# Expert layer of a token tower: the preparation of its last two input chunks in smaller pieces, some of them on GpSimd

## The chip, the cores and the metric

One NeuronCore of a Trainium2 chip runs the kernel. TensorE (PE), VectorE (DVE), ScalarE (ACT), GpSimd (POOL) and SyncE (SP) each work through their own instruction list and wait for one another by semaphores. The metric is the device time of one execution in microseconds. Shorter is better.

## What is computed

The kernel computes a small two-layer language tower for 2048 tokens of width 64: an embedding, a Mamba block, a tree of experts, an attention with 8 heads, and a layer of 16 experts of which each token uses two. The change touches the last of them, and ends of the attention ahead of it:

```python
def _L1_ffn_ref(x, gate_w, gate_b, w1, b1, w2, b2, gamma, beta):
    gate_logits = x @ gate_w + gate_b                      # 16 experts
    topk_vals, topk_idx = jax.lax.top_k(gate_logits, K)    # K = 2
    topk_w = jax.nn.softmax(topk_vals, axis=-1)
    h = jax.nn.relu(jnp.einsum('bsh,ehf->bsef', x, w1) + b1)
    expert_out = jnp.einsum('bsef,efh->bseh', h, w2) + b2
    sel = jnp.take_along_axis(expert_out, topk_idx[:, :, :, None], axis=2)
    moe = jnp.sum(topk_w[..., None] * sel, axis=2)
    y = x + moe
    mu = jnp.mean(y, axis=-1, keepdims=True)
    var = jnp.var(y, axis=-1, keepdims=True)
    return (y - mu) / jnp.sqrt(var + EPS) * gamma + beta
...
h = h + _L1_attn_ref(_layernorm(h, axis=-1), ...)
h = h + _L1_ffn_ref(_layernorm(h, axis=-1), ...)
```

## The kernel before

The 2048 tokens are 16 tiles of 128, and four of them make a chunk of 512 columns. Every engine's list is written out by hand, so the place of a step in the Python loops is its place in the list.

**Attention** walks through 320 steps (`NS_ALL`), one for each block of keys of a pair of head and query chunk. In a step PE makes scores (L1126, L1127), ACT two exponentials of them (L1514, L1515), POOL a remainder `plo` (L758), and PE, four steps later (`LAG_V`), multiplies them with the values (L1146, L1148). Six steps behind a pair's last one PE projects the head (L1158) and DVE adds it to the residual `h3` (L2038). Up to head 7 PE also makes the scores for the row maxima (L1102); DVE takes the maxima (L2008) and copies the turned ones (`max_row`, L2022), for which the pair's first scores wait.

**The expert layer** takes, in each of four chunks, 16 experts. A chunk is prepared so: `variance` and `normalise` (layer normalisation of `h3` into `xn`, with a square root of ACT between them, `ln_std`), `turn_inputs` (PE, L1181), `inputs_hi` (ACT, L1489) and `inputs_lo` (DVE, L2057 and L2058), which split the turned inputs in two parts. Then come `gate_logits` (PE, L1187), `top_values` and `top_places` (DVE: the two best experts and their numbers), an exponential of ACT, `gate_weights` (DVE: softmax weights, compared with the expert numbers, into `ge`), `gate_parts` (DVE: three bfloat16 parts of `ge` in `g3`, a view of the tile `wqk`, L2105 and L2108), `turn_gates` (PE, L1193), and `gates_bf16` (DVE, L2119). `EARLY` are chunks 0 and 1, `THIRD` chunk 2, `FOURTH` chunk 3, `LATE` both of the last. EARLY is prepared at attention's end; THIRD is normalised there, FOURTH between the experts of chunk 0, and the gates of LATE between those of chunk 1.

For each expert PE runs `up` (two matmuls L1253, and L1258, which spreads the expert's gate over the partitions), ACT a relu (L1573), DVE the product with the gate (L2217, into PSUM for even experts and into SBUF for odd ones), ACT or POOL a rounded copy (L1560, L819), DVE (even) or POOL (odd, L826) the remainder, and six experts later (`LAG`) PE runs `down` (L1267). PE runs at most two experts ahead of the relu and the product. Ahead of the first `down` of a chunk stands the bias matmul (L1291). In each chunk after the first, PE turns the sum of the chunk before (`finish`, L1275), DVE adds it, and POOL and DVE do the final normalisation in pieces (`centre`, `chunk_variance`, `scale_chunk`, `shift_chunk`).

Steps between experts are placed by conditions on `(c, e)`, chunk and expert: a step at (0, 7) stands behind expert 7 of chunk 0.

## Time and profile before

| | us |
|---|---|
| median of 3 runs | 989.33 |
| lowest and highest | 987.83, 989.48 |
| profiled execution | 992.57 |
| its span | 990.9 |
| PE busy in the span | 793.3 (80%) |
| DVE busy | 720.7 (73%) |
| POOL busy | 637.5 (64%) |
| ACT busy | 597.6 (60%) |

The mean granted TensorE clock is 0.898. The profile is of one execution, 3.2 us longer than the median of the runs. Times in it count from the first instruction. A line names the engine, the source line, what is written and read (several tiles of the kernel share one name where they share memory: `qk` holds the split operands, `arena` and `late` many work tiles, `wqk` the gate parts), the shape, and the idle time ahead of it with the engine that ended it. Attention ends near 870 us and the experts run from 878 to 981 us.

### The profile page before, as it was taken

What the parts mean: (1) busy time and instruction counts of PE and PEld (TensorE: products, weight loads), DVE (VectorE), ACT (ScalarE), POOL (GpSimd) and SP (SyncE); (2) the same over time, 40 slices, a digit from 0 to 9 for tenths busy, and PEclk for the clock granted to TensorE, in tenths of its full rate; (3) what the DMA queues carried; (4) which work ended last, traced back from release to release, by engine and by line L of the source; (5) the groups of instructions that cost most, each with busy time, mean ns of one, the idle gap of its engine ahead of it and who ended that gap; (6) DMA issues with size and microseconds to landing.
All of it is one profiled execution on the core that took longest, in us unless ns stands there. A gap on an engine that the chain in (4) does not pass through costs nothing.

```text
span 990.9 us, 13251 instructions
## 1 busy us (share of the span) xinstructions
PE 793.3 (80%) x3815; PEld 553.6 (56%) x3816; DVE 720.7 (73%) x1455; ACT 597.6 (60%) x1176; POOL 637.5 (64%) x601
## 2 busy tenths in 40 slices
PE   1648887853359994579999999999999999888896
PEld 1212222223259984356777777677777777655564
DVE  5368999986925546758777777777878787577885
ACT  3446666643514433446777778777777786756783
POOL 7105666620676626146989888888889897844585
PEclk9977999977568985579999999999999998978998
DMA  3600000029010001000000000000000000000000
GB/s 26 142 0 1 0 1 1 0 39 156 15 63 12 17 11 27 0 1 1 1 1 1 1 1 1 1 1 1 1 1 1 1 1 1 1 1 0 1 6 17
DMA packets 32268, 13.75 MB, mean 14 GB/s; under 512 B 27266, under 2 KB 30471, under 8 KB 32202
## 3 DMA queue, kind: packets, MB, share of 16 engines
q1 hardware_dynamic: 30666, 11.30, 5.8%
q0 software_dynamic: 1536, 1.67, 1.3%
q8 instruction: 29, 0.48, 0.2%
q14 instruction: 37, 0.30, 0.1%
HBM read 9.53 MB, written 3.44 MB: 13 GB/s over the span
## 4 chain that ended last, share of the span: by engine, by line
PE 52%; DVE 18%; POOL 12%; ACT 10%; issue 6%; DMA 2%; POOLq 0%; SPq 0%; ACTq 0%; DVEq 0%
POOL arena L682 8%; PE ps L1102 6%; PE ps L1034 5%; PE ps L1126 5%; PE ps L1146 5%; PE ps L1127 5%; PE ps L1148 5%; ACT late L1400 3%; PE ps L1253 3%; PE ps L1158 3%; PE ps L1015 3%; PE ps L1267 2%; DVE mx L2008 2%; POOL slots_x L712 2%; ACT arena L1515 2%
## 5 line engine op out<-in xcount | busy, mean ns | idle before, releaser
L758 POOL TENSOR_TENSOR plo<-arena,phi 128x512 fp32r<-128x512 f32 (+1 forms) x320 | 362.8, 1134 | 85.5 <-ACT arena L1515 50.2
L1514 ACT ACTIVATE phi<-ps 128x512 fp32r<-128x512 f32 (+1 forms) x320 | 173.3, 541 | 114.9 <-PE ps L1127 62.9
L2008 DVE TENSOR_REDUCE mx<-ps 128x1 f32<-128x512 f32 (+2 forms) x320 | 188.7, 608 | 52.4 <-PE ps L1102 46.1
L1515 ACT ACTIVATE arena<-ps 128x512 f32<-128x512 f32 (+1 forms) x320 | 172.4, 539 | 0.0
L682 POOL TENSOR_TENSOR arena<-arena,late 128x512 f32<-128x512 f32 x64 | 81.1, 1268 | 97.3 <-DVE arena L1752 65.7
L1102 PE MATMUL ps<-qk 128*128 128x512 f32 (+2 forms) x320 | 123.2, 403 | 9.0 <-DVE mx L2008 7.1
L1146 PE MATMUL ps<-phi,vx 128*128 128x512 f32 (+1 forms) x320 | 126.9, 397 | 2.9 <-issue 2.9
L1126 PE MATMUL ps<-qk 128*128 128x512 f32 (+1 forms) x320 | 122.2, 382 | 5.3 <-ACT arena L1515 3.1
L1148 PE MATMUL ps<-plo,vx 128*128 128x512 f32 (+1 forms) x320 | 118.7, 371 | 1.0 <-POOL plo L758 0.9
L1127 PE MATMUL ps<-qk 128*128 128x512 f32 (+1 forms) x320 | 118.4, 370 | 0.0
L933 PE MATMUL ps<-arena,ident 128*128 128x512 f32 x128 | 72.1, 645 | 22.0 <-POOL arena L682 21.9
L1752 DVE TENSOR_TENSOR_SCAN arena<-ps,arena 128x512 f32<-128x512 f32 x64 | 80.7, 1262 | 0.0
L1102 PEld LDWEIGHTS ps<-qk 128*128 128x128 f32 x320 | 61.7, 199 | 25.4 <-DVE mx L2008 13.4
L1126 PEld LDWEIGHTS ps<-qk 128*128 128x128 f32 x320 | 61.8, 193 | 20.9 <-ACT arena L1515 10.3
L1146 PEld LDWEIGHTS ps<-phi,vx 128*128 128x128 f32 x320 | 62.7, 196 | 12.2 <-issue 3.6
L1148 PEld LDWEIGHTS ps<-plo,vx 128*128 128x128 f32 x320 | 61.6, 192 | 11.4 <-POOL plo L758 2.9
L1127 PEld LDWEIGHTS ps<-qk 128*128 128x128 f32 x320 | 61.6, 192 | 9.1
L1400 ACT ACTIVATE late<-ps 128x512 f32<-128x512 f32 x64 | 38.2, 597 | 43.1 <-POOL arena L682 43.1
L725 POOL TENSOR_TENSOR arena<-arena 128x768 f32 (+1 forms) x32 | 46.4, 1474 | 25.4 <-PE ps L1015 21.1
L826 POOL TENSOR_TENSOR qk<-arena,qk 128x512 fp32r<-128x512 f32 x32 | 41.4, 1292 | 32.8 <-ACT qk L1560 28.2
L1267 PE MATMUL ps<-qk 128*128 128x512 f32 x128 | 54.3, 513 | 2.1 <-POOL qk L826 2.1
L2006 DVE TENSOR_TENSOR ps<-ps,mask_q 128x128 f32<-128x128 f32 x128 | 37.4, 292 | 23.8 <-PE ps L1102 22.8
(366 smaller groups left out, 1584.3 us busy)
## 6 DMA issues: line engine op xcount, KB each, us to landing
w2a_raw<-in_L_ffn_w2s SPq DMA_DIRECT2D x7, 512.0 KB, 8.3
w<-in_L_ffn_w SPq DMA_DIRECT2D x3, 512.0 KB
slots_x<-arena SPq DMA_DIRECT2D x4, 304.0 KB, 3.2
arena<-slots_x SPq DMA_DIRECT2D x1, 912.0 KB, 4.7
w2a_raw<-in_L_ffn_w2s SPq DMA_DIRECT2D x2, 256.0 KB, 6.0
slots_y<-sq SPq DMA_DIRECT2D x4, 128.0 KB, 2.4
slots_y<-xn SPq DMA_DIRECT2D x4, 128.0 KB, 2.4
out_h<-xn SPq DMA_DIRECT2D x4, 128.0 KB, 2.0
```

Of the source, the lines that this page charges most:

```text
L682: pool.tensor_tensor(hc[:, g % 4, :], hs[:, g % DS, :], c_sb[:, g % 2, :], ALU.mult).then_inc(s_hc, 1)
L758: pool.tensor_tensor(plo[:, g % RING, lo:BANK], pt[:, g % RING, lo:BANK], phi[:, g % RING, lo:BANK].bitcast(F32), ALU.subtract).then_inc(s ...
L1102: m = pe.matmul(ps[:, g % 3, 0:w], q1[:, h % 2, q0:q0 + P], k1[:, jc * BANK:jc * BANK + w], start=True, stop=True)
L1126: pe.matmul(ps[:, bank, lo:BANK], k1[:, k * P:(k + 1) * P], q1[:, h % 2, qs], start=True, stop=False)
L1127: m = pe.matmul(ps[:, bank, lo:BANK], k2[:, k * P:(k + 1) * P], q2[:, h % 2, qs], start=False, stop=k < 4 * ic)
L1146: pe.matmul(ps[:, bank, lo:BANK], vx[:, k, :], phi[:, g % RING, lo:BANK], start=(k == 0), stop=False)
L1148: pe.matmul(ps[:, bank, lo:BANK], vx[:, k, :], plo[:, g % RING, lo:BANK], start=False, stop=last)\
L1267: m = pe.matmul(ps[:, 4 + c % 2, :], w2p[:, w, :, :].rearrange("p k e -> p (k e)"), hp[k][:, w % HR, :], start=False, stop=(w == NE - 1 an ...
L1514: act.activation(phi[:, g % RING, lo:BANK], ps[:, 3 + g % 2, lo:BANK], ACT.Exp)
L1515: act.activation(pt[:, g % RING, lo:BANK], ps[:, 3 + g % 2, lo:BANK], ACT.Exp).then_inc(s_ex, 1)
L1752: dve.tensor_tensor_scan(hs[:, k, :], ps[:, 4 + g % 2, :], dbu[:, g % 2, :], hs[:, k, BANK - 1:BANK] if c else 0.0, ALU.mult, ALU.add).the ...
L2008: dve.tensor_reduce(mx[:, n % 2, r, jc:jc + 1], ps[:, g % 3, 0:w], AX_X, ALU.max).then_inc(s_mxd, 1)
```

## The change

The change moves steps of DVE, ACT and PE to other places, splits the preparation of the last two chunks by chunk, and gives parts of it to POOL.

1. The clearing of `g3` and the addition that makes `ident2` move from attention step 303 to step 61.
2. The square root of EARLY moves from ACT step 307 to 306, turning EARLY's inputs from PE step 310 to 309, their ACT copies from 311 to 310, EARLY's logits from PE step 315 to 313, EARLY's gates are turned at PE step 322 instead of 323, and the exponential comes at ACT step 318 instead of 320. DVE picks EARLY's experts ahead of THIRD's variance instead of behind it, and casts chunk 0's turned gates ahead of THIRD's normalisation.
3. FOURTH's normalisation is done in pieces: mean on DVE ahead of the experts, centring and squares on POOL at (0, 1), variance on DVE at (0, 4), reciprocal at (0, 6), scaling on POOL at (0, 5).
4. THIRD gets logits at (0, 1), picks at (0, 2) and (0, 4), its exponential at (0, 6), comparisons and weights on DVE at (0, 8), products and sum on POOL at (0, 9), bfloat16 parts on POOL at (0, 11). FOURTH gets the same in chunk 1, with its exponential at (1, 6).
5. The table of the square root comes back behind (1, 9) instead of (1, 10), the shift of the residual on POOL moves from (0, 13) to (1, 1), and POOL waits for its own remainder behind every odd expert but the last. FOURTH's gates are turned at (2, 2) instead of (2, 1) and cast at (2, 4) instead of (2, 2).

The number of operations on the data stays, but for the halves of what was done on both late chunks at once. The core of the diff:

```diff
+            def centre_fourth():
+                pool.wait_ge(s_cm, 1)
+                st.did(pool.tensor_tensor(cen[:, FOURTH, :], h3[:, FOURTH, :], wide_tile(0, FOURTH), ALU.add))
+                st.after()
+                pool.tensor_tensor(sq[:, FOURTH, :], cen[:, FOURTH, :], cen[:, FOURTH, :], ALU.mult).then_inc(s_cq, 1)
+                pool.wait_ge(s_cq, 1)
+            def scale_fourth():
+                pool.wait_ge(s_cr, 1)
+                pool.tensor_tensor(xn[:, FOURTH, :], cen[:, FOURTH, :], wide_tile(4, FOURTH), ALU.mult).then_inc(s_xn, 1)
+            def gates_by_tile(tiles, n):
+                pool.wait_ge(s_tw, n)
+                for j, d in ((0, ge), (1, ge2)):
+                    st.did(pool.tensor_tensor(d[:, tiles, :], d[:, tiles, :],
+                                              tw[:, j, tiles].unsqueeze(2).to_broadcast([P, TPC, NE]), ALU.mult))
+                    st.after()
+                st.did(pool.tensor_tensor(ge[:, tiles, :], ge[:, tiles, :], ge2[:, tiles, :], ALU.add))
+            def gates_split(tiles, n):
+                rest = ge
+                for k in range(3):
+                    gk = g3[:, tiles, 32 * k:32 * k + NE]
+                    m = pool.tensor_copy(gk, rest[:, tiles, :])
+                    if k < 2:
+                        st.did(m)
+                        st.after()
+                        st.did(pool.tensor_tensor(ge2[:, tiles, :], rest[:, tiles, :], gk, ALU.subtract))
+                    rest = ge2
+                m.then_inc(s_g, 1)
...
-                if (c, e) in ((0, 13), (1, 5), (2, 1), (2, 9)) or (c and e == 13) or (c >= 2 and e in (5, 7)):
+                if e in (1, 3, 5, 7, 9, 11, 13):
                     pool.wait_ge(s_hlp, g // 2 + 1)
...
-                if step == NS_ALL + LAG_V - 1:
+                if step == NS_ALL + 2:
                     pe.wait_ge(s_g, 1)
...
+                    if (c, e) == (0, 1):
+                        pe.wait_ge(s_xtm, 3)
+                        gate_logits(THIRD, 5)
-                    if (c, e) == (0, 13):
+                    if (c, e) == (0, 11):
                         pe.wait_ge(s_xn, 11)
+                        pe.wait_ge(s_lgc, 2)
                         turn_inputs(3)
...
-                    if (c, e) == (1, 7):
-                        act.wait_ge(s_d, 2)
-                        act.activation(tw[:, 1, LATE], tw[:, 0, LATE], ACT.Exp).then_inc(s_e, 1)
+                    if (c, e) == (0, 6):
+                        act.wait_ge(s_d, 2)
+                        act.activation(tw[:, 1, THIRD], tw[:, 0, THIRD], ACT.Exp).then_inc(s_e, 1)
+                    if (c, e) == (1, 6):
+                        act.wait_ge(s_d, 3)
+                        act.activation(tw[:, 1, FOURTH], tw[:, 0, FOURTH], ACT.Exp).then_inc(s_e, 1)
...
+            def gates_for_gpsimd(tiles, n):
+                io = iota_e[:, :].unsqueeze(1).to_broadcast([P, TPC, NE])
+                st.after()
+                for j, d in ((0, ge), (1, ge2)):
+                    st.did(dve.tensor_tensor(d[:, tiles, :], io, topf[:, tiles, j:j + 1].to_broadcast([P, TPC, NE]), ALU.is_equal))
+                gate_weights(tiles, n)
+                st.after()
+                dve.sem_inc(s_tw, 1)
...
-                    if (c, e) == (0, 7):
-                        dve.wait_ge(s_hd, NU)
-                        variance(h3, FOURTH)
-                    if (c, e) == (0, 11):
-                        normalise(xn, 12, FOURTH)
-                    if (c, e) == (0, 15):
+                    if (c, e) == (0, 2):
+                        top_values(THIRD, 5, 2)
+                    if (c, e) == (0, 4):
+                        fourth_variance()
+                        top_places(THIRD)
+                    if (c, e) == (0, 6):
+                        dve.wait_ge(s_std, 13)
+                        dve.reciprocal(stat[:, 4, FOURTH], stat[:, 3, FOURTH]).then_inc(s_cr, 1)
+                    if (c, e) == (0, 8):
+                        gates_for_gpsimd(THIRD, 2)
+                    if (c, e) == (0, 14):
                         inputs_lo(3)
...
                     if (c, e) == (1, 8):
-                        gate_weights(LATE, 2)
-                    if (c, e) == (1, 11):
-                        gate_parts(LATE)
+                        gates_for_gpsimd(FOURTH, 3)
```

PE from the last steps of attention to the second expert, before (line numbers in these pieces are each kernel's own; L1193 turns gates, L1181 turns the third chunk's inputs, L1253 and L1258 are `up`):

```order
L1148 MATMUL ps<-plo,vx 128x256
L1146 MATMUL ps<-phi,vx 128x128
L1148 MATMUL ps<-plo,vx 128x128
L1193 MATMUL ps<-identb,wqk 96x128 x8
L1181 MATMUL ps<-ident,xn 64x128 x4
L1158 MATMUL ps<-wu,ot 128x65 x4
L1253 MATMUL ps<-qk 128x512 x2
```

and after, where L1241 turns gates, L1194 and L1196 are the values, and L1235 makes logits:

```order
L1196 MATMUL ps<-plo,vx 128x256
L1241 MATMUL ps<-identb,wqk 96x128 x8
L1194 MATMUL ps<-phi,vx 128x128
L1196 MATMUL ps<-plo,vx 128x128
L1229 MATMUL ps<-ident,xn 64x128 x4
L1206 MATMUL ps<-wu,ot 128x65 x4
L1301 MATMUL ps<-qk 128x512 x2
L1306 MATMUL ps<-late,sel 128x512
L1301 MATMUL ps<-qk 128x512 x2
L1306 MATMUL ps<-late,sel 128x512
L1235 MATMUL ps<-gw,xt 128x16 x4
```

The turned gates stand ahead of the last values step, and four logits matmuls behind expert 1.

DVE in chunk 0, before, from expert 6 on (L2217 is the product, L2178 the remainder, L1609 to L1619 the variance):

```order
L2217 TENSOR_TENSOR ps<-arena,ps 128x512
L2217 TENSOR_TENSOR arena<-arena,ps 128x512
L2178 TENSOR_TENSOR qk<-ps,qk 128x512
L1609 TENSOR_REDUCE stat<-late 128x4
L1611 TENSOR_SCALAR stat<-stat 128x4
L1613 TENSOR_TENSOR cen<-late,stat 128x256
L1615 TENSOR_TENSOR sq<-cen 128x256
L1617 TENSOR_REDUCE stat<-sq 128x4
L1619 TENSOR_SCALAR stat<-stat 128x4
L2217 TENSOR_TENSOR ps<-arena,ps 128x512
```

and after, from expert 4 on (L2296 is the product, L2257 the remainder):

```order
L2296 TENSOR_TENSOR ps<-arena,ps 128x512
L2186 TENSOR_REDUCE stat<-sq 128x4
L2188 TENSOR_SCALAR stat<-stat 128x4
L2130 MAX_INDEX topi<-top,lg 128x8 x4
L2131 TENSOR_TENSOR tw<-top 128x4
L2134 CAST topf<-topi 128x8
L2296 TENSOR_TENSOR arena<-arena,ps 128x512
L2257 TENSOR_TENSOR qk<-ps,qk 128x512
L2296 TENSOR_TENSOR ps<-arena,ps 128x512
L2313 RECIPROCAL stat<-stat 128x4
L2296 TENSOR_TENSOR arena<-arena,ps 128x512
L2257 TENSOR_TENSOR qk<-ps,qk 128x512
```

The six operations of the variance are gone; two of them stand behind expert 4, with the places of the best two experts.

POOL in chunk 0, before (L826 and L819 are the remainder and the copy of odd experts):

```order
L826 TENSOR_TENSOR qk<-arena,qk 128x512
L819 CAST qk<-arena 128x512
L826 TENSOR_TENSOR qk<-arena,qk 128x512 x2
L819 CAST qk<-arena 128x512
L826 TENSOR_TENSOR qk<-arena,qk 128x512 x2
L819 CAST qk<-arena 128x512
L826 TENSOR_TENSOR qk<-arena,qk 128x512 x2
L775 TENSOR_TENSOR late<-late,betb 128x768
L819 CAST qk<-arena 128x512
```

and after, from expert 7 on (L862 and L855):

```order
L862 TENSOR_TENSOR qk<-arena,qk 128x512 x2
L795 TENSOR_TENSOR ge<-ge,tw 128x64 x2
L798 TENSOR_TENSOR ge<-ge 128x64
L855 CAST qk<-arena 128x512
L862 TENSOR_TENSOR qk<-arena,qk 128x512
L805 CAST wqk<-ge 128x4x16
L809 TENSOR_TENSOR ge<-ge,wqk 128x64
L805 CAST wqk<-ge 128x4x16
L809 TENSOR_TENSOR ge<-ge,wqk 128x64
L805 CAST wqk<-ge 128x4x16
L862 TENSOR_TENSOR qk<-arena,qk 128x512
L855 CAST qk<-arena 128x512
```

Eight operations on the gates stand behind experts 9 and 11, and the wide shift of the residual has left the chunk.

## Rows read from the trace of the kernel before

**Rows 1.** PE's waits, 846 to 936 us: total us, times, longest us.
```profile
PE ps L1193 <- DVEq L2111: 5.7, 2, 3.3
...
PE ps L1126 <- ACT arena L1515: 3.1, 2, 2.3
...
PE ps L1258 <- DVE ps L2217: 2.6, 2, 2.4
...
PE ps L1258 <- DVE arena L2217: 1.2, 1, 1.2
...
PE ps L1253 <- ACT arena L1573: 0.7, 1, 0.7
```

**Rows 2.** Busy time by stretch: us, PE, PEld, DVE, ACT, POOL, clock, DMA, GB/s.
```profile
878.20:883.20 5.00, 4.99 (x12) 2.66 (x13) 3.27 (x7) 3.01 (x5) 0.00 (x0) 0.50 0.00 0
...
950.00:970.00 20.00, 19.91 (x89) 13.26 (x88) 16.39 (x30) 16.43 (x30) 16.15 (x18) 1.00 0.03 7
```

**Rows 3.** PE in order of time: start us, us, line, operation, count, [idle before].
```profile
518.41 0.40 PE L1126 MATMUL ps<-qk 128*128 128x512 f32 x1
...
853.42 1.81 PE L1158 MATMUL ps<-wu,ot 128*128 128x65 f32 x8
...
855.02 1.67 PE L1181 MATMUL ps<-ident,xn 128*64 128x128 f32 x8
...
862.69 1.85 PE L1187 MATMUL ps<-gw,xt 128*128 128x16 f32 x16
...
874.06 1.09 PE L1193 MATMUL ps<-identb,wqk 128*96 128x128 bf16 x8 [3.34 <-DVEq L2111]
...
879.20 0.65 PE L1258 MATMUL ps<-late,sel 96*128 96x512 bf16 x1
...
902.98 0.39 PE L1258 MATMUL ps<-late,sel 96*128 96x512 bf16 x1
...
935.07 0.39 PE L1258 MATMUL ps<-late,sel 96*128 96x512 bf16 x1
...
936.23 0.39 PE L1258 MATMUL ps<-late,sel 96*128 96x512 bf16 x1
```

**Rows 4.** ACT in order of time.
```profile
847.71 1.28 ACT L1327 ACT_TABLE_LOAD   x1
...
858.53 1.07 ACT L1489 ACTIVATE qk<-ps 64x512 fp32r<-64x512 f32 x2
```

**Rows 5.** DVE in order of time.
```profile
517.22 0.68 DVE L2022 CAST qk<-ps 2x512 fp32r<-2x512 f32 x1
...
842.47 0.70 DVE L2149 MEMSET wqk<- 128x768 uint32 x1 [0.23 <-issue]
...
873.72 0.23 DVE L2105 CAST wqk<-ge 128x128 bf16<-128x128 f32 x1
...
885.35 0.69 DVE L2217 TENSOR_TENSOR ps<-arena,ps 128x512 f32<-128x512 f32 x1
...
885.95 0.68 DVE L2217 TENSOR_TENSOR arena<-arena,ps 128x512 f32<-128x512 f32 x1
...
890.32 0.41 DVE L1609 TENSOR_REDUCE stat<-late 128x4 f32<-128x256 f32 x1
...
927.96 1.38 DVE L2108 TENSOR_TENSOR ge<-ge,wqk 128x128 f32<-128x128 f32 x1
...
929.63 0.29 DVE L2108 TENSOR_TENSOR ge<-ge,wqk 128x128 f32<-128x128 f32 x1
```

**Rows 6.** POOL's groups by form: busy us, mean ns of one, idle before.
```profile
L826 POOL TENSOR_TENSOR qk<-arena,qk 128x512 fp32r<-128x512 f32 x32 | 41.4, 1292 | 32.8 <-ACT qk L1560 28.2 <-PE ps L1267 3.2
...
L819 POOL CAST qk<-arena 128x512 fp32r<-128x512 f32 x16 | 9.8, 612 | 6.9 <-DVE arena L2217 6.4 <-POOL xt L782 0.2
...
L793 POOL TENSOR_TENSOR cen<-xn,stat 128x256 f32<-128x256 f32 x3 | 1.8, 613 | 0.2
...
L701 POOL TENSOR_TENSOR arena<-arena 128x16 f32<-128x16 f32 x1 | 0.2, 249 | 0.0
```

More of the change, by code:

```diff
@@ L1216, in _ @@
                     n_projected += 1
-                if step == 310:
+                if step == 309:
                     pe.wait_ge(s_we, N_WE)
@@ L2111, in gate_parts, with fourth_mean, fourth_variance @@
                 dve.sem_inc(s_g, 1)
-            def gates(tiles, n):
-                gate_weights(tiles, n)
-                gate_parts(tiles)
+            def gates_for_gpsimd(tiles, n):
+                io = iota_e[:, :].unsqueeze(1).to_broadcast([P, TPC, NE])
+                st.after()
+                for j, d in ((0, ge), (1, ge2)):
+                    st.did(dve.tensor_tensor(d[:, tiles, :], io, topf[:, tiles, j:j + 1].to_broadcast([P, TPC, NE]), ALU.is_equal))
+                gate_weights(tiles, n)
+                st.after()
+                dve.sem_inc(s_tw, 1)
+            def fourth_mean():
+                dve.wait_ge(s_hd, NU)
+                st.did(dve.tensor_reduce(stat[:, 0, FOURTH], h3[:, FOURTH, :], AX_X, ALU.add))
+                st.after()
+                dve.tensor_scalar(stat[:, 0, FOURTH], stat[:, 0, FOURTH], -1.0 / E, None, ALU.mult).then_inc(s_cm, 1)
+            def fourth_variance():
+                dve.wait_ge(s_cq, 1)
+                st.did(dve.tensor_reduce(stat[:, 1, FOURTH], sq[:, FOURTH, :], AX_X, ALU.add))
+                st.after()
+                dve.tensor_scalar(stat[:, 2, FOURTH], stat[:, 1, FOURTH], 1.0 / E, EPS, ALU.mult, ALU.add).then_inc(s_var, 1)
             def gates_bf16(c):
@@ L2145, in _ @@
                     weights_lo(W_LO.index(step))
-                if step == 303:
+                if step == 61:
                     dve.wait_ge(s_vw, 5)
@@ L2152, in _ @@
                     dve.sem_inc(s_id2, 1)
+                if step == 303:
                     dve.wait_ge(s_hd, NU - 2)
```

81 lines of the change are left out of this document (48 added, 33 removed).

## The prediction

> **What bounds the kernel now.** I read the slices of the page first: TensorE (PE) is 90% busy or more from the middle of attention on, and dips only between 850 and 935 us, where the expert layer starts. So the change is worth what it takes out of that stretch, and the next view is who PE waited for in it. Five lines hold 13.3 us [rows 1]: 5.7 us in two waits, the longer of 3.3, for the gate parts that VectorE (DVE) writes (L2111 releases L1193), 3.1 us for exponentials, 2.6 + 1.2 us for DVE's product of an expert (L2217), 0.7 us for a relu. Idle is not the whole price. The stretch table shows the granted clock at 0.50 in 878.2 to 883.2, some us behind the wait that ends at 874.06; in 950 to 970, where no such wait stands, it is 1.00 and PE is busy 19.91 of 20 us [rows 2]. 0.50 is the 1.2 GHz level; one 512-column matmul of L1258 takes 0.65 us at it (879.20) and 0.39 at 2.4 GHz [rows 3].
>
> The third view is PE's order of time. L1258 runs once an expert, so its starts are a ruler: an undisturbed expert is 1.16 us (935.07 to 936.23), the first chunk's 16 experts last 879.20 to 902.98 = 23.8 us and the second chunk's 902.98 to 935.07 = 32.1 us [rows 3], against 16 x 1.16 = 18.6 plus that chunk's single matmul groups. Chunks 2 and 3 run near that floor, so the change can win in the lead-in and in chunks 0 and 1 only.
>
> Ahead of it the chain is: ScalarE (ACT) loads the square-root table (847.71) and then the exponential's again, PE turns inputs (855.02), ACT copies them at 858.53, and DVE then works almost without a pause to the last gate part at 873.72 [rows 3 to 5].
>
> **Part 1, the memset and ident2 (step 303 to step 61).** They leave DVE at 842 us, where ACT's tables and not DVE set the end, and stand now in mid attention. The memset is 0.70 us [rows 5]; the addition behind it, 64 columns, I put at 0.45. They go ahead of the copy of the row maxima (L2022, 517.22 to 517.90), on which the next unit's scores wait; those start at 518.41 [rows 3, 5]. So 1.15 us less the 0.5 us of slack is **+0.6 us** (bounds 0 and 1.2). If the slack is larger it costs nothing.
>
> **Part 2, the lead-in.** The square root moves from ACT step 307 to 306, the turned inputs from PE step 310 to 309. Before, PE waits 2.3 us, the longest of its waits for L1515 [rows 1], for the exponential behind both loads of 1.28 us; the copy `ot` stands between the loads too. After, that copy is behind them, PE goes on some 1.5 us earlier, and the transposes no longer stand behind the projection of 1.81 us (853.42) [rows 3]. That puts them at 851.8 instead of 855.02, 3.2 us (1.5 + 1.8) earlier, and ACT's copies, which wait for one exponential less, at about 855.0 instead of 858.53: 3.5 us. DVE's run from there to the last gate part holds the same instructions as before, since the third chunk's sums still stand ahead of the weights; only the picks now come before the sums. The logits, moved to step 313, do not quite keep up: three steps of 1 us behind the projection PE reaches them near 859.0, they take 1.85 us (862.69), and DVE is ready for them near 860.2, so it waits 0.7 us. The turned gates start 3.5 - 0.7 = 2.8 us earlier, near 871.2.
>
> From there to the first expert the new order is longer. DVE's cast of chunk 0's turned gates, 512 columns, which I price as a DVE operation of L2217's width (0.69), now stands ahead of the third chunk's normalisation, and waits for four of the turns; PE's last values step (about 0.6 us) stands behind the turns. From the turned gates to the first L1258 it was 874.06 to 879.20 = 5.1 us; I make it 5.9. Net **-2.0 us** (bounds -3.5, if the order costs nothing, and 0, if DVE is held up for 2 us). What then comes last is what did before: the split input of chunk 2.
>
> **Part 3, chunk 0.** Removed from DVE: the fourth chunk's variance in one block of 3.1 us after expert 7, from 890.32 on [rows 5], behind which PE idles 2.4 us [rows 1] and then runs some us at the low clock. In its place the mean goes where DVE waits for the first relu, 0.6 us go behind expert 4, and GpSimd (POOL) gets three 128x256 operations of 0.61 us. Added to DVE: the third chunk's picks, 0.5 us behind expert 2 and 1.0 behind expert 4, and 1.2 us behind expert 8 (comparisons and weights, each half as wide as the rows of before). The input split (two of about 0.69) stays. Of 5.1 us before, 5.0 are there after, but in five pieces instead of three. An insert costs nothing up to about 1.2 us behind an even expert (the product is due two experts on), so the pair behind expert 4, 1.6 us, loses some 0.5. The added table load behind expert 6 is 1.28 us [rows 4], and ahead of it ACT has the copy of hidden 5 to do, which waits for the delayed product 5: relu 7 comes some 2 us late, PE loses 1.0 to 1.5. Logits of the third chunk: 8 small matmuls, 0.6 to 1.0 us at the low clock. From the first expert at t, product 7 ends at about t + 13.7, and nine more experts at 1.16, one 0.4 us group of transposes and 0.3 of small waits put expert 0 of chunk 1 22.4 us behind expert 0: **-1.4 us**. The floor is DVE's own: 24 operations at 0.60 apart (885.35, 885.95) = 14.4, + 5.0, + 1.0 to the first product = 20.4.
>
> **Part 4, chunk 1.** Removed: a wait for the split of the fourth chunk's inputs (now made behind expert 14, two experts ahead of its use); DVE's weights of both late chunks behind expert 8, which cost PE 1.2 us [rows 1]; and the parts behind expert 11, 1.38 us of them in one operation (927.96) that takes 0.29 at 929.63 [rows 5]. For those PE idled 2.4 us (5.7 less 3.3, [rows 1]) and then ran at the low clock to 935. DVE keeps 0.5, 1.0, 1.2, 1.05 and 0.68 us, each behind an even expert. Floor of PE: 18.6, + 0.9 for the bias matmul, + 0.9 for turning the sum, + 0.6 for logits, + 0.3 for turned gates = 21.3. Left are the square-root table behind expert 9, which cost 0.7 us before [rows 1], and 0.8 for DVE operations held up as at 927.96. 22.8 instead of 32.1: **-9.3 us**.
>
> POOL carries what DVE lost. No row has its 128x64 forms; the neighbours are 0.25 us (128x16) and 0.61 (128x256) [rows 6]. I take 0.33, nearer the small one in size, and 0.08 between dependents. Eight pieces a chunk are 3.3 us, gaps included. The hidden parts are 8 x 1.29 + 4 x 0.61 [rows 6] + gaps = 13.2 us a chunk as before. Chunk 1 adds both residual shifts (1024 columns, at 0.61 for 256: 2.4) and the centring (1.3): 20.2 us of 22.8. Chunk 0 has 18.5 of 22.4. Followed piece by piece, the last hidden part of chunk 1 ends about 1 us ahead of its down matmul, so POOL's work stays hidden, barely.
>
> **Part 5, chunk 2.** The last gates are cast behind expert 4 instead of 2, behind a reciprocal, and must be there for the bias matmul of expert 6: **+0.3 us** (0 to 0.6). The tail is untouched; the wait for `chunk_ready` is long satisfied.
>
> **The sum.** 0.6 - 2.0 - 1.4 - 9.3 + 0.3 = -11.8 us. The profiled execution took 992.57 us (span 990.9), the median of the runs is 989.33, 3.2 less. So 980.8 for a profiled execution like it, and 989.33 - 11.8 = **977.5 us** as the median.
>
> **A rule weighed.** The row first: the subtraction ge<-ge,wqk takes 1.38 us at 927.96 and 0.29 at 929.63 [rows 5], and the excess is of the size of one POOL operation of 1.29 us [rows 6]. The Trainium skill (SBUF — State Buffer, "Who interferes with whom") says that a VectorE operation with two SBUF inputs is blocked for the whole of a GpSimd operation that reads SBUF. By that rule, which speaks against giving POOL more work, the trace agrees, and it stands beside the first rival.
>
> **Rivals.** (a) DVE's groups are held up. Four groups (behind experts 4 and 8 of both chunks) contain operations on SBUF alone, beside a POOL that is now busier. If each loses half of a 1.29 us operation or more, 4 x 0.65 to 0.9, less the 0.8 counted, is about +2.3: **979.8**. For: the row above. Against: most of the groups are picks and weights of a few columns, over before a second POOL operation starts. (b) POOL becomes the bound: at 0.61 us a piece, chunk 1 would hold 22.5 us against 22.8 and the slack of 1 us at its end is gone; with chunk 0's part, about +4: **981.5**. (c) The pieces fit better than I think: chunk 0 at its 20.4 us floor and chunk 1 at 21.5: -3.3, **974.2**. (d) Slower than before: POOL's small pieces are dear. To eat 11.8 us and the slack of 2.6 + 3.9 us, 16 pieces must cost 1.15 us more each, about 1.5 us instead of 0.33; at 1.9 us the time would be **996**. Against: 256 columns cost 0.61 [rows 6]. (e) The early pieces don't do what they say, the next wait (logits, table) takes the place of each removed one, and the time stays within 0.2% of 989.3: the two L2217 lines and the second L1193 wait of [rows 1] would have to come back under other releasers: **989**.
>
> **Chances.** Forecast (975.2 to 979) 0.45, (a) 0.17, (b) 0.14, (c) 0.18, (d) 0.03, (e) 0.03. The cases (a) to (c) all lie below 987.4. A difference of 0.2%, about 2 us, is what a measurement here can tell from none. Faster 0.95, same 0.02, slower 0.03. The range takes in (a), (b) and (c) with part 2's bounds: 972.5 to 982.5; what is left out is (d), (e) and the far ends.
>
> **What would show it.** PE's waits from 846 to the end of chunk 1: no line on gate parts over 2 us but the one ahead of the first expert (about 2.5 us), none on the input split in chunk 1. First L1258 near 877, its first 16 experts 22.4 us apart, the next 16 22.8, the clock 1.00 in chunk 1. POOL's 128x64 pieces at 0.3 us. At step 64 of attention a wait of about 0.6 us on DVE. I am wrong if PE waits for POOL in chunk 1, if the low clock comes back there, or if relu 7 of chunk 0 is not late.

## The result, and the profile after

| | before | after |
|---|---|---|
| median of 8 runs | 990.08 | 984.18 |
| lowest and highest | 987.83, 992.90 | 979.98, 985.92 |
| profiled execution, its span | 992.57, 990.9 | 984.36, 982.6 |
| mean granted clock | 0.898 | 0.905 |

The ratio is 0.9933, interval [0.9912, 0.9953]: 6.6 us are gained (4.7 to 8.7) where 11.8 were forecast. The sign was right, but 984.18 lies outside the range of 972.5 to 982.5.

PE's waits from 840 to 970 us in the changed kernel (total us, times, longest us) answer to [rows 1]:

```profile
PE ps L1241 <- DVEq L2167: 2.7, 1, 2.7
PE ps L1174 <- ACT arena L1569: 2.5, 1, 2.5
PE ps L1306 <- DVE arena L2296: 2.3, 4, 1.2
...
PE ps L1301 <- ACT arena L1628: 0.7, 1, 0.7
...
PE ps L1301 <- DVE qk L2116: 0.6, 1, 0.6
PE ps L1301 <- DVE late L2192: 0.4, 1, 0.4
```

One wait for gate parts is left where there were two (L1241), and the 2.4 us wait for an even product, which stood behind the fourth chunk's variance, is gone. The wait for an odd expert's product (L2296 into `arena`) is not new, but it has grown: 2.3 us in four waits, the longest of 1.2 and now in chunk 0, where before there was one, of 1.2 us, in chunk 1. PE in order of time, to be laid beside [rows 3]; L1306 is the ruler here:

```profile
512.91 0.40 PE L1159 MATMUL ps<-nident_r,mhl 128*2 128x128 f32 x4 [0.70 <-DVE late L2096]
...
516.99 0.50 PE L1174 MATMUL ps<-qk 128*128 128x512 f32 x1 [0.61 <-DVE qk L2080]
...
534.58 0.50 PE L1150 MATMUL ps<-qk 128*128 128x512 f32 x1 [0.20 <-DVE mx L2066]
...
839.24 0.40 PE L1159 MATMUL ps<-nident_r,mhl 128*2 128x128 f32 x4 [0.88 <-DVE late L2096]
...
870.72 0.75 PE L1241 MATMUL ps<-identb,wqk 128*96 128x128 bf16 x8 [2.65 <-DVEq L2167]
...
876.78 0.65 PE L1306 MATMUL ps<-late,sel 96*128 96x512 bf16 x1
...
878.53 1.73 PE L1235 MATMUL ps<-gw,xt 128*128 128x16 f32 x8
...
895.41 0.39 PE L1306 MATMUL ps<-late,sel 96*128 96x512 bf16 x1 [1.23 <-DVE arena L2296]
...
901.66 0.39 PE L1306 MATMUL ps<-late,sel 96*128 96x512 bf16 x1
...
925.64 0.39 PE L1306 MATMUL ps<-late,sel 96*128 96x512 bf16 x1
```

The kernel before has the same marks of attention at these times:

```profile
515.11 0.40 PE L1111 MATMUL ps<-nident_r,mhl 128*2 128x128 f32 x4 [0.69 <-DVE late L2038]
...
534.82 0.50 PE L1102 MATMUL ps<-qk 128*128 128x512 f32 x1 [0.17 <-DVE mx L2008]
...
841.12 0.41 PE L1111 MATMUL ps<-nident_r,mhl 128*2 128x128 f32 x4 [0.91 <-DVE late L2038]
```

They cut both spans into the same pieces, so the change can be followed piece by piece (us):

| piece | before | after | difference | forecast |
|---|---|---|---|---|
| start to 512.91 (515.11) | 515.1 | 512.9 | -2.2 | 0 |
| the early memset, to 534.58 (534.82) | 19.7 | 21.7 | +2.0 | +0.6 |
| attention, to 839.24 (841.12) | 306.3 | 304.7 | -1.6 | 0 |
| lead-in, to the first L1306 (L1258) | 38.1 | 37.5 | -0.5 | -2.0 |
| chunk 0 | 23.8 | 24.9 | +1.1 | -1.4 |
| chunk 1 | 32.1 | 24.0 | -8.1 | -9.3 |
| chunks 2 and 3, tail | 55.8 | 57.0 | +1.2 | +0.3 |

Two rows hold 3.8 us, and no edit stands in them. There the instructions are the same and the clock differs: the mean granted clock of 450 to 500 us is 0.97 before and 1.00 after, and of 800 to 840 us 0.91 and 0.96. How much this can be shows the first row: in the profiles of all kernels of this document that mark falls between 507.7 us (clock up to it 0.87) and 515.1 (0.84), though nothing was edited ahead of it. So a piece says more than a span. The other five rows sum to -4.4 before rounding, the profiled spans differ by 8.3, and the runs say 6.6. Chunk 1 is what made the kernel faster. Every other piece gave less than was forecast, or took something back.

VectorE (DVE) in order of time, at five places where a tiny operation lasts long, and at one (889.19) where it does not:

```profile
519.09 1.19 DVE L2074 TENSOR_TENSOR mhl<-mx,mhl 128x4 fp32r<-128x4 f32 x1
...
886.54 0.85 DVE L2131 TENSOR_TENSOR tw<-top 128x4 f32<-128x4 f32 x1
...
889.19 0.16 DVE L2313 RECIPROCAL stat<-stat 128x4 f32<-128x4 f32 x1
...
892.73 1.20 DVE L2173 TENSOR_TENSOR ge<-iota_e,topf 128x64 f32<-128x64 f32 x2
...
915.05 1.25 DVE L2138 TENSOR_SCALAR tw<-tw 128x4 f32<-128x4 f32 x1
...
929.42 0.81 DVE L2278 TENSOR_SCALAR stat<-stat 128x4 f32<-128x4 f32 x1
```

And POOL in order of time, what ran beside them:

```profile
518.97 1.29 POOL L757 TENSOR_TENSOR plo<-arena,phi 128x512 fp32r<-128x512 f32 x1 [1.30 <-issue]
...
886.10 1.28 POOL L862 TENSOR_TENSOR qk<-arena,qk 128x512 fp32r<-128x512 f32 x1
...
888.87 1.28 POOL L862 TENSOR_TENSOR qk<-arena,qk 128x512 fp32r<-128x512 f32 x1 [1.49 <-ACT qk L1615]
...
892.43 1.29 POOL L862 TENSOR_TENSOR qk<-arena,qk 128x512 fp32r<-128x512 f32 x1
...
915.00 1.29 POOL L862 TENSOR_TENSOR qk<-arena,qk 128x512 fp32r<-128x512 f32 x1
...
928.91 1.29 POOL L862 TENSOR_TENSOR qk<-arena,qk 128x512 fp32r<-128x512 f32 x1
```

At the four 128x4 operations the ends agree to 0.03 us: 520.28 and 520.26, 887.39 and 887.38, 916.30 and 916.29, 930.23 and 930.20. In other executions or chunks the same operations take 0.14 to 0.17 us. So each of the four waited for the end of a POOL operation, and of the two comparisons of L2173 the first did: 1.07 of the 1.20 us are its own, and it ends at 893.80, POOL's at 893.72. Not every small operation is held: the reciprocal of L2313, 128x4 from SBUF to SBUF like the others, took 0.16 us in the midst of a POOL operation (888.87 to 890.15). These 1.3 us operations were there before; the change moved small DVE operations beside them.

POOL's own pieces, its groups by form (busy us, mean ns of one, idle before):

```profile
L805 POOL CAST wqk<-ge 128x64 bf16<-128x64 f32 x6 | 1.4, 236 | 0.4
L809 POOL TENSOR_TENSOR ge<-ge,wqk 128x64 f32<-128x64 f32 x4 | 1.2, 306 | 0.3
...
L798 POOL TENSOR_TENSOR ge<-ge 128x64 f32<-128x64 f32 x2 | 0.6, 322 | 0.2
```

They are as cheap as estimated (0.24 to 0.32 each, estimated 0.33), and PE waits nowhere in chunks 0 and 1 for POOL.

### The profile page after: what moved, and what is told of

It reads as the page before. It is cut to its first block, busy times and chain, and to the rows that moved or that the text cites. A ratio compares the mean times of both kernels' runs of the same rounds, so it can differ in the third digit from the quotient of the medians.

```text
span 982.6 us, 13287 instructions
## 1 busy us (share of the span) xinstructions
PE 788.1 (80%) x3815; PEld 548.9 (56%) x3816; DVE 721.4 (73%) x1452; ACT 598.7 (61%) x1177; POOL 644.2 (66%) x620
## 3 DMA queue, kind: packets, MB, share of 16 engines
q0 software_dynamic: 1536, 1.67, 1.3%
## 4 chain that ended last, share of the span: by engine, by line
PE 50%; DVE 18%; POOL 13%; ACT 11%; issue 6%; DMA 2%; POOLq 0%; SPq 0%; ACTq 0%; DVEq 0%
POOL arena L681 8%; PE ps L1150 6%; PE ps L1082 5%; PE ps L1174 5%; PE ps L1194 5%; PE ps L1175 5%; PE ps L1196 5%; ACT late L1454 4%; PE ps L1063 3%; PE ps L1206 2%; DVE mx L2066 2%; PE ps L1301 2%; POOL slots_x L711 2%; ACT arena L1569 2%; PE ps L1315 2%
## 5 line engine op out<-in xcount | busy, mean ns | idle before, releaser
L1194 PE MATMUL ps<-phi,vx 128*128 128x512 f32 (+1 forms) x320 | 126.6, 396 | 2.9 <-issue 2.9
L1196 PE MATMUL ps<-plo,vx 128*128 128x512 f32 (+1 forms) x320 | 117.9, 368 | 1.6 <-POOL plo L757 1.5
L981 PE MATMUL ps<-arena,ident 128*128 128x512 f32 x128 | 72.3, 647 | 21.8 <-POOL arena L681 21.7
L1194 PEld LDWEIGHTS ps<-phi,vx 128*128 128x128 f32 x320 | 62.6, 196 | 12.1 <-issue 3.6
L1196 PEld LDWEIGHTS ps<-plo,vx 128*128 128x128 f32 x320 | 61.5, 192 | 12.1 <-POOL plo L757 3.8
L1454 ACT ACTIVATE late<-ps 128x512 f32<-128x512 f32 x64 | 38.2, 596 | 43.0 <-POOL arena L681 42.3
L862 POOL TENSOR_TENSOR qk<-arena,qk 128x512 fp32r<-128x512 f32 x32 | 41.2, 1287 | 23.2 <-ACT qk L1615 20.2
L2064 DVE TENSOR_TENSOR ps<-ps,mask_q 128x128 f32<-128x128 f32 x128 | 37.3, 291 | 22.7 <-PE ps L1150 21.8
L1315 PE MATMUL ps<-qk 128*128 128x512 f32 x128 | 51.6, 490 | 2.2 <-POOL qk L862 2.2
```

What stands on the lines that cost most here:

```text
L1194: pe.matmul(ps[:, bank, lo:BANK], vx[:, k, :], phi[:, g % RING, lo:BANK], start=(k == 0), stop=False)
L1196: pe.matmul(ps[:, bank, lo:BANK], vx[:, k, :], plo[:, g % RING, lo:BANK], start=False, stop=last)\
L1454: act.activation(c_sb[:, g % 2, :], ps[:, 2 + g % 2, :], ACT.Copy).then_inc(s_cc, 1)
```

## The experiments

The last is the kernel before with one edit, the others are the changed kernel with one or more. The first four rows are group 1, the next four group 2, the last three group 3. Each group ran on a chip of its own, together with the kernel before; medians of before were 990.13, 989.73 and 990.25. The changed kernel itself ran in group 1 only, so kernels of groups 2 and 3 are set against it by their ratios; where intervals overlap, the runs alone don't tell two kernels apart, and the pieces have to. The other columns are PE's time between the marks of the table above, in one profiled execution of each.

| kernel | median | ratio, interval | memset piece | lead-in | chunk 0 | chunk 1 | chunk 2 |
|---|---|---|---|---|---|---|---|
| changed, again | 984.36 | 0.9940 [0.9923, 0.9957] | 21.7 | 37.5 | 24.9 | 24.0 | 21.5 |
| memset back | 982.44 | 0.9927 [0.9902, 0.9953] | 19.7 | 38.2 | 24.9 | 24.0 | 21.5 |
| lead-in back | 987.26 | 0.9969 [0.9947, 0.9992] | 21.7 | 38.6 | 24.9 | 24.0 | 21.5 |
| third chunk later | 983.35 | 0.9925 [0.9892, 0.9959] | 21.7 | 36.5 | 21.7 | 24.5 | 21.8 |
| no POOL pieces | 984.16 | 0.9949 [0.9925, 0.9973] | 21.7 | 37.5 | 24.9 | 24.0 | 20.8 |
| no table loads | 982.85 | 0.9927 [0.9899, 0.9956] | 21.7 | 37.5 | 23.8 | 23.3 | 21.5 |
| gates on DVE | 989.84 | 1.0012 [0.9987, 1.0036] | 21.7 | 37.5 | 27.1 | 25.9 | 23.6 |
| later, fourth as a block | 986.37 | 0.9972 [0.9945, 0.9999] | 21.7 | 37.5 | 25.2 | 25.2 | 21.5 |
| memset back and later | 981.03 | 0.9898 [0.9877, 0.9920] | 19.7 | 38.1 | 22.0 | 24.6 | 21.8 |
| logits twice | 984.54 | 0.9943 [0.9925, 0.9962] | 21.7 | 36.4 | 26.6 | 24.0 | 21.5 |
| before, memset early | 991.24 | 1.0013 [1.0000, 1.0026] | 21.7 | 39.9 | 23.5 | 30.9 | 20.7 |

### The changed kernel again

> The changed kernel again, as the base of this job. The trace's bill of the change against the kernel before: attention +0.6 us (step 64), lead-in -0.5, chunk 0 of the experts +1.1 (24.9 instead of 23.8 us), chunk 1 -8.1 (24.0 instead of 32.1), chunks 2, 3 and the tail +1.1: -5.8 in all, near 984. If part of the 8.3 us by which the two profiled spans differ is luck with the low clock inside attention (1.9 us of it lies ahead of every edit but one), the ratio stays at 0.993 to 0.994; if the profile is representative it is 0.9915.

984.36, with every piece of the expert layer within 0.03 us of the first profile. So a piece of the expert layer can be read from one profile, while a time moves with the clock: the twelve runs lie at 982.2 to 982.5 us where the mean granted clock is 0.912 to 0.914 and at 986.3 where it is 0.902.

### Part 1: the memset

```diff
-                if step == 61:
+                if step == 303:
```

> The clearing of g3 and ident2 go back from attention step 61 to 303, nothing else. Theory of the trace: PE's wait of 0.61 us for the copy of the row maxima at step 64 goes, and at 842 us they are covered by ACT's table loads: 0.6 us faster than x0_after. Rival: in attention the time was absorbed by the next wait, and at 842 they delay the variance: 0 to 1 us slower than x0_after.

The median is 1.9 us lower, but the intervals overlap, and the two profiled spans are equal, since attention behind the piece (306.2 us against 304.8) and the lead-in (38.2 against 37.5) stood longer at the low clock in this one. The piece itself decides. PE in order of time with the memset back:

```profile
510.82 0.40 PE L1159 MATMUL ps<-nident_r,mhl 128*2 128x128 f32 x4 [0.70 <-DVE late L2096]
...
528.80 0.33 PE L1150 MATMUL ps<-qk 128*128 128x128 f32 x1 [0.59 <-DVE mx L2066]
530.52 0.50 PE L1150 MATMUL ps<-qk 128*128 128x512 f32 x1 [0.17 <-DVE mx L2066]
```

That is 19.7 us, as in the kernel before, against 21.7. The wait of 0.6 us at 516.99 was forecast and is there. It is not the whole price: DVE comes late to the next maxima, its 128x4 subtraction (L2074) meets a POOL operation and takes 1.19 us instead of 0.16, and behind it PE waits 1.3 us for maxima in three waits (with the memset back 0.8 in two) and 0.3 us for the subtraction's own result. Part 1 alone, put into the kernel before:

> The kernel before with only the memset of g3 and ident2 moved from step 303 to step 61, part 1 alone. Theory A (behind the late copy DVE stays late, and a tiny operation of the maxima is held up by a GpSimd operation that it would have missed): from the step's projection at 515 us to the 128x512 matmul near 535 it takes 21.7 us in place of 19.7, and the run is 2.0 us slower than the kernel before, 992 against 990, ratio 1.002. Theory B (the prediction: only the 0.6 us of one wait): 20.3 us there, and 0.6 us slower, which is within the noise.

510.63 to 532.34 is again 21.7 us, with the same subtraction at 1.20 us, and the median is 991.24 beside 990.25. The interval excludes a gain and reaches down to no difference at all. The piece is clear: 21.7 us in all ten profiles with the memset early, 19.7 in the three others. The 2.0 us hold for the piece; the ratio of the last kernel gives 1.3 (0 to 2.6).

### Part 2: the lead-in

```diff
-                if step == 309:
+                if step == 310:
...
-                if step == NS_ALL + 2:
+                if step == NS_ALL + LAG_V - 1:
...
-                if g == 306:
+                if g == 307:
...
-                    gates_bf16(0)
                     normalise(xn, 11, THIRD)
                     st.after()
                     dve.sem_inc(s_xn, 1)
+                    gates_bf16(0)
```

The other steps of part 2 went back with these.

> Only the lead-in (part 2) goes back to the order of before: square root, turned inputs, logits, exponential, turned gates, picks and casts at their old steps. The prediction priced part 2 at -2.0, so this kernel would be 2.0 us slower than x0_after. The theory from the trace is that part 2 gives 0.5: DVE's run was longer by operations held up beside GpSimd, and the new order of casts costs 0.9. Then this kernel is 0.5 us slower, and its first low-clock stretch, from the turned gates on, is about 10 us instead of 13.

The median is 2.9 us higher, though the intervals overlap, and the piece 1.1 us longer, so part 2 is worth 1 to 3 us. The shorter stretch at the low clock that was expected behind the turned gates did not come: it is 13.7 us, as in the changed kernel. What part 2 is worth in one execution hangs on the clock: with the new lead-in the piece is 36.4 to 38.2 us long in these profiles, with the old one 38.1 (before), 38.6 and 39.9. Of the profiles with the new lead-in, two ran the eight transposes at full clock, the one with the third chunk later and the one with the logits twice, and their piece is 36.4 to 36.5 us. PE there, third chunk later:

```profile
841.52 0.40 PE L1159 MATMUL ps<-nident_r,mhl 128*2 128x128 f32 x4 [0.88 <-DVE late L2096]
...
852.60 1.04 PE L1229 MATMUL ps<-ident,xn 128*64 128x128 f32 x8
```

In the changed kernel the transposes took 1.58 us, the matmuls behind them 0.63 instead of 0.39, and the piece 37.5. Before, the transposes took 1.67 and the projection 1.81 at the low level [rows 3], and the piece 38.1.

The steps can be laid beside each other as times from the last mark of attention (841.12 before, 839.24 after). The transposes start 2.8 us earlier and ACT's copies of them 2.4 (17.4 and 15.0 us behind the mark), the turned gates 1.5, the first expert 0.5.

### Part 3: when the third chunk's gates are made

```diff
-                    if (c, e) == (0, 1):
+                    if (c, e) == (0, 6):
                         pe.wait_ge(s_xtm, 3)
                         gate_logits(THIRD, 5)
...
-                    if (c, e) == (0, 2):
+                    if (c, e) == (0, 8):
                         top_values(THIRD, 5, 2)
...
-                    if (c, e) == (0, 8):
+                    if (c, e) == (0, 12):
                         gates_for_gpsimd(THIRD, 2)
```

The places go to (0, 10), the exponential to (0, 11), POOL's pieces to (0, 13) and (0, 15).

> The third chunk's gate chain stands four to six experts later in chunk 0: logits at (0,6) instead of (0,1), picks at (0,8) and (0,10), exponential at (0,11), comparisons and weights at (0,12), GpSimd's pieces at (0,13) and (0,15). Theory L, the logits: eight narrow matmuls took 1.73 us at the low clock behind expert 1 and kept the clock low for longer; at full clock they take 0.9. The first 16 experts then take 22.5 us instead of 24.9, and the time is 2 us below x0_after. Rival D, VectorE's load: its pieces cost PE the same wherever they stand, the 16 experts stay at 24 or more, and the waits move to experts 10 to 14.

Chunk 0 takes 21.7 us instead of 24.9. The median moves by 1.0 us only, well inside the intervals, and chunks 1 and 2 give back 0.9. The stretch table (us, PE, clock, DMA, GB/s) of 880 to 884 us, first of the changed kernel, then of this one:

```profile
880.00:884.00 4.00, 4.00 (x12) 0.50 0.00 0
```

```profile
880.00:884.00 4.00, 3.87 (x13) 0.93 0.00 0
```

The eight narrow logits matmuls took 1.73 us at (0, 1) and 0.96 at full clock. Without them in the stretch the clock was back at 2.4 GHz 10.2 us after it fell, with them 13.7 (read from stretches of 1 us): 10.2 in all three profiles with the later gates, 13.6 to 13.7 in all seven with one set of logits at (0, 1). But more was moved than the logits. PE waits less in chunk 0, 0.9 us instead of 2.3, and its longest wait there, again for the product behind the comparisons, is 0.7 us:

```profile
898.50 0.39 PE L1306 MATMUL ps<-late,sel 96*128 96x512 bf16 x1 [0.71 <-DVE arena L2296]
```

DVE's comparisons took 0.70 us (at 896.33) instead of 1.20. So of the wait of 1.23 us some 0.5 go with the hold-up, and 0.7 come from the inserted operations themselves. An estimate of the 3.1 us (24.88 less 21.74): 1.3 less waiting, 0.8 for the logits, and the 1.0 that is left for experts that no longer run at the low level.

To see what the logits alone do, they were doubled:

```diff
+                        for t in range(THIRD.start, THIRD.stop):
+                            at = (t - THIRD.start) * NE
+                            pe.matmul(ps[:, 5, at:at + NE], xt[:, t * P:(t + 1) * P], gw[:, :], start=True, stop=True)
                         gate_logits(THIRD, 5)
```

> The changed kernel with the third chunk's logits made twice at (0, 1), the first time for nothing. Theory A (they stand on PE's path at the 1.2 GHz level and the narrow matmuls keep that level going): chunk 0 grows by 1.7 us for the second set and by more if the clock comes back later still, 26.6 to 28 us in place of 24.9, and the run is 1.7 to 3 us slower than the changed kernel. Theory B (PE is ahead of DVE in that stretch, so their time is taken out of waits): chunk 0 grows by less than 0.7 us.

PE in order of time, then the stretch table behind it:

```profile
879.72 1.73 PE L1351 MATMUL ps<-gw,xt 128*128 128x16 f32 x8
881.29 1.87 PE L1235 MATMUL ps<-gw,xt 128*128 128x16 f32 x8
```

```profile
884.00:887.00 3.00, 3.00 (x9) 0.50 0.00 0
887.00:888.00 1.00, 1.00 (x5) 0.78 0.00 0
```

Chunk 0 grew by 1.7 us, the second set in full: PE is the bound here, and nothing hides the logits. The clock came back 17.1 us after its fall, 3.4 later than with one set. That did not lengthen the chunk beyond the 1.7, which is the lower end of theory A, and the median of six runs, 984.54 (ratio 0.9943, against 0.9940), does not show even that. So the logits at this place cost their own time, and hold the low clock for longer; what that second effect costs is not separated by these runs.

The second price is ACT's table. Here the exponential is left out, and a copy stands in its place:

```diff
-                        act.activation(tw[:, 1, THIRD], tw[:, 0, THIRD], ACT.Exp).then_inc(s_e, 1)
+                        act.activation(tw[:, 1, THIRD], tw[:, 0, THIRD], ACT.Copy).then_inc(s_e, 1)
```

The same was done for FOURTH in chunk 1.

> The exponential of the top-two difference of the last two chunks is a copy instead, so ACT loads no exponential table at (0,6) and no square-root table at (1,9). Theory: each load costs PE about 0.7 us (its two waits for L1628 and what follows), so 1.4 us below the changed kernel, 0.7 in each chunk. Rival: both loads fall in time that VectorE's pieces cost anyway, 0.3 us or less.

Chunk 0 is 1.1 and chunk 1 0.7 us shorter; the forecast had 1.0 to 1.5 and 0.7. The median is 1.5 us lower, which the intervals don't tell from none. The relu wait of 0.7 us is gone, but the 1.2 us wait on DVE's product behind expert 8 is still there, 1.35 now. DVE in order of time:

```profile
891.08 0.43 DVE L2173 TENSOR_TENSOR ge<-iota_e,topf 128x64 f32<-128x64 f32 x2
891.44 1.26 DVE L2138 TENSOR_SCALAR tw<-tw 128x4 f32<-128x4 f32 x1
```

The comparisons now fit in 0.43 us, and the next 128x4 operation is held up instead.

### Part 3: the fourth chunk in pieces

On top of the third chunk's later gates, the fourth chunk's normalisation was put back into one block of DVE work behind expert 7, with the inverse behind expert 11 and the steps that hang on them (square root, turned inputs, their split) one to five experts later:

```diff
-                    if (c, e) == (0, 4):
-                        fourth_variance()
+                    if (c, e) == (0, 7):
+                        dve.wait_ge(s_hd, NU)
+                        variance(h3, FOURTH)
```

> As x3_third_later, but the fourth chunk's normalisation is again one block of VectorE behind expert 7 (with the square root at (0,10), the normalisation at (0,11), turned inputs at (0,13)). Theory: PE idles 2.4 us behind expert 9 and then runs at the low clock, chunk 0's 16 experts take 3 us more than in x3_third_later. Rival: the block costs no more than its pieces, 1 us or less.

PE's waits from 876 to 930 us:

```profile
PE ps L1302 <- DVE ps L2290: 2.6, 2, 2.4
...
PE ps L1231 <- DVE qk L2112: 1.1, 1, 1.1
```

The wait of 2.4 us of [rows 1] is back at its old size, and a wait for the input split in chunk 1 is back too (1.1 us; 0.9 in the kernel before). Against the kernel with the later gates alone chunk 0 grows by 3.4 us and chunk 1 by 0.7; the ratios, 0.9972 and 0.9925, point the same way, but their intervals overlap. That the block costs PE about 3 us was expected right, but not how: the low clock behind the wait did not come. The granted clock is 1.00 from 883 to 927 us, where the kernel before had 0.50 from 894 to 897. So the wait by itself is dear enough, and whether the clock falls behind it differs from kernel to kernel.

### Part 4: GpSimd's share

```diff
-                for j, d in ((0, ge), (1, ge2)):
-                    st.did(pool.tensor_tensor(d[:, tiles, :], d[:, tiles, :],
...
-                rest = ge
-                for k in range(3):
...
-                m.then_inc(s_g, 1)
+                pool.sem_inc(s_g, 1)
```

> Leaves out GpSimd's products, sum and bfloat16 parts of the gates of the last two chunks (16 operations of 128x64); semaphores and all else as in the changed kernel. Theory: GpSimd's work is hidden, the time is that of the changed kernel or at most 0.5 us below. Rival (b) of the prediction, GpSimd as the bound, or its pieces holding VectorE's operations up: 2 us or more below.

Here GpSimd's 16 operations on the gates are left out. Nothing changes in chunks 0 and 1, down to the waits on DVE's product (2.3 us in four, the longest 1.2). They are hidden, and it is not they that hold DVE up in chunks 0 and 1. Chunk 2 alone is 0.65 us shorter: at (2, 2) POOL's remainder (928.22 to 929.51) is over before DVE's 128x4 operation starts:

```profile
929.46 0.41 DVE L2260 TENSOR_REDUCE stat<-sq 128x4 f32<-128x256 f32 x1
929.90 0.17 DVE L2262 TENSOR_SCALAR stat<-stat 128x4 f32<-128x4 f32 x1
```

0.17 where the changed kernel has 0.81. And the other way, the same work given back to DVE:

```diff
-                if (c, e) == (0, 9):
-                    gates_by_tile(THIRD, 1)
-                if (c, e) == (0, 11):
-                    gates_split(THIRD, 2)
...
+                    if (c, e) == (0, 10):
+                        gate_products(THIRD)
+                    if (c, e) == (0, 12):
+                        gate_parts(THIRD)
+                    if (c, e) == (1, 12):
+                        gate_products(FOURTH)
+                    if (c, e) == (2, 0):
+                        gate_parts(FOURTH)
```

> The finer pieces stay, but none of the gates' work is on GpSimd: VectorE does the products at (0,10) and (1,12) and the bfloat16 parts at (0,12) and (2,0). Theory: VectorE is within 2 us of the floor of chunks 0 and 1, and 0.9 + 1.6 us more a chunk in four inserts cost PE 1 to 3 us in all against the changed kernel. Rival: cutting the work in pieces is what helps, and GpSimd is not needed: within 0.5 us of the changed kernel.

PE's waits from 871 to 950 us:

```profile
PE ps L1298 <- DVE arena L2295: 5.2, 7, 1.6
PE ps L1298 <- DVE ps L2295: 1.4, 1, 1.4
PE ps L1293 <- DVE late L2191: 1.0, 1, 1.0
...
PE ps L1233 <- DVEq L2159: 0.8, 1, 0.8
```

Each of the three chunks is 2.0 to 2.2 us longer, 6.3 in all, twice the most that was expected. The ratio is 1.0012, its interval clear of the changed kernel's, and nothing is left of the gain. What makes the changed kernel faster is not only that the work is cut up but that a part of it leaves DVE.

### Both corrections together

The memset back at step 303, and the third chunk's gates later.

> The changed kernel with the memset of g3 and ident2 back at step 303 and the third chunk's gate chain (logits, picks, exponential, weights, GpSimd's parts) four to five experts later. Theory A (a block of DVE work in step 61 costs 2.0 us, as the profile of the kernel with the memset back shows between its rows of 511 and 531 us, and the logits in the low-clock stretch keep PE at 1.2 GHz some 3 us longer): the two gains add up, 2.0 and 2.3 us less what the first two kernels share in noise, so 980 to 981 as the median against 984.4 for the changed kernel, chunk 0 in 21.7 us, chunk 1 in 24.5. Theory B (the prediction's prices: 0.6 us for the memset, and chunk 0 long only by operations held up here and there): 0.6 and 1.0, so 982.5 to 983, and chunk 0 at 24 us again.

981.03 us, ratio 0.9898 [0.9877, 0.9920], with 980 to 981 us expected. This version beats the kernel before clearly. It also lies below the changed kernel's repeat, of [0.9923, 0.9957], though by little, from six runs and on another chip; the first measurement's interval, [0.9912, 0.9953], still overlaps it. The memset piece is at 19.7 us and chunk 0 at 22.0, so the two gains do not get in each other's way.

## Why the prediction was wrong, point by point

- **What bounds the kernel**: right. The gain is in chunk 1, and the low level of the clock there was part of the price: 0.93 in the mean of 902 to 926 us before, 1.00 after. How large a part was not separated.
- **Part 1, +0.6 us: mis-sized, +2.0 in the piece.** The step read "1.15 us less the 0.5 us of slack" and stopped at the first wait. That wait came as forecast, 0.61 us, though partly by luck: the addition took 0.16 us, where 0.45 were put in, so the slack was smaller than 0.5 too. But DVE had no slack for the next maxima, and a late DVE met a POOL operation it had missed before. The bounds 0 and 1.2 were for the first wait only.
- **Part 2, -2.0 us: -0.5 in the profile**, 1.1 and 2.9 by the kernel with it undone. The steps: the transposes came 2.8 us earlier (3.2 forecast), but they took 1.58 us at the low clock, and ACT's copies came only 2.4 us earlier (3.5 forecast). The logits were no wait, DVE got to them at 859.6 (0.7 forecast). DVE's run from the split inputs to the last gate part took 15.7 instead of 14.8 us, where the same was forecast, with operations in it held up (L2131, 128x8, 0.86 us instead of 0.29). From the turned gates to the first L1306 it was 6.06 us (5.9 forecast). The size is within the bounds given.
- **Part 3, -1.4 us: the failed step, +1.1.** The forecast was 22.4 us, and 24.9 came. Its sum has a slip: product 7 at 13.7 and "nine more experts" give 24.8; 22.4 comes out with seven, which is what is left of the chunk when product 7 lets expert 9 go. Expert 9 started 14.9 us behind the first (13.7 forecast), and from there the chunk took 10.0 (8.7). The terms that were wrong: "Logits of the third chunk: 0.6 to 1.0 us at the low clock": they took 1.73 us, all of it on PE's path. "Behind expert 8 1.2 us": two comparisons took 1.20 us by themselves, and PE idled 1.23 us for the product behind them; L2131 took 0.85. Relu 7 was late, as forecast (PE waits 0.7 us for it). The insert rule, that 1.2 us behind an even expert cost nothing, failed twice over: it counted durations without a POOL operation beside them, and with the gates moved, where the comparisons were held up less, PE still waited 0.7 us behind them. With the gates moved on the chunk takes 21.7, which is better than the forecast.
- **Part 4, -9.3 us: the mechanism came as forecast, the size was -8.1.** Full clock throughout, no wait for the input split, none for POOL. The 24.0 us are 1.2 more than forecast. One operation behind expert 8 was held up by 1.1 us (L2138), where 0.8 was allowed for all.
- **Part 5, +0.3 us: +1.2**, 0.7 of it in chunk 2, where L2278 was held up by 0.64 us; without the hold-up (no POOL pieces) the chunk is 0.65 us shorter. Behind the last L1306 it is 0.4 us more. No edit does that: the last eight turns (L1323) took 1.97 us instead of 1.64, as they stood in the low clock from their start, and over all profiles that stretch lasts 15.5 to 16.4 us.
- **The rivals**: (a), groups held up, is part of what came, and dearer than priced. Its 979.8 counted four groups of the expert layer; it was at work in attention, in the lead-in and in chunk 2 as well. (b), POOL as the bound, fell with the kernel without POOL's pieces. (c) held for neither chunk. (d) fell: the pieces cost 0.24 to 0.32 us. (e) fell.
- **The rule weighed**, the Trainium skill (SBUF — State Buffer, "Who interferes with whom"): the trace agrees with it at L2074, L2131 and the first comparison of L2173, which have two inputs in SBUF. The Trainium skill (the same section) has the operation that issues second wait, whichever of the two engines it is on, where the prediction named VectorE alone. Of the operations with one input the Trainium skill (the same section) counts copies, casts and `tensor_scalar` as able to take both port pairs when their operands meet its conditions. The 128x4 `tensor_scalar` of L2138 and L2278 were held up, at 1.25 and 0.81 us, and the agreement of their ends with POOL's shows by what. The prediction's "operations on SBUF alone" was too wide a class: the reciprocal of L2313 ran freely beside POOL in 0.16 us, and so did the picks of L2130 (0.16 each, beside the POOL operation of 886.10). That tiny ones would be "over before a second POOL operation starts" was the wrong argument, because one POOL operation is enough.
- **What stays open**: the five changed pieces sum to -4.4 us and the runs say -6.6. In the two profiles the rest is in attention and ahead of it, where the clock's low stretches fell elsewhere. The runs don't show what moves them. It is not the memset alone: with it back at step 303 one profile has 0.91 in 800 to 840 us (memset back) and one 0.96 (memset back and later), and with it early both values occur too (lead-in back 0.91, changed 0.96). No kernel was run with POOL's 1.3 us operations moved away, so that they hold DVE up is read from the ends alone. How chunk 0's excess divides between logits, clock, table load and waits is an estimate.

## What to carry to other kernels

Price a small VectorE operation with two SBUF inputs, or a `tensor_scalar` on SBUF, in a program whose GpSimd is two thirds busy with 1.3 us operations, at its own 0.15 us or at up to 1.25, and look at what runs beside it before calling an insert free. A displaced step is to be followed until the engine it delays has caught up, not to the first wait. And keep narrow matmuls out of the stretch in which the clock is low and PE is the bound: five experts later they cost PE 0.96 us instead of 1.73, and the clock was back 3.5 us sooner.
